# Key stacks placed by DMA: one ScalarE copy per key half, and the second half filled at step 40

**Profiler page.** One profiled execution on the slowest core, in us unless ns is written; L12 is line 12 of the kernel. 1 busy time (PEld: TensorE's weight loads), 2 busy tenths in 40 slices (PEclk: granted clock), 3 DMA queues, 4 the chain that ended last, 5 costly groups with the idle time before them and its releaser, 6 DMA issues.

```text
span 1242.7 us, 25307 instructions
## 1 busy us (share of the span) xinstructions
PE 1045.0 (84%) x6717; PEld 739.9 (60%) x6718; DVE 740.6 (60%) x1659; ACT 770.0 (62%) x1787; POOL 507.3 (41%) x922
## 2 busy tenths in 40 slices
PE   4648889999999999999997899999925683799990
PEld 3524445555555555555543788888823463799990
DVE  7757567666676776666763544434458891455545
ACT  3425767788787877887875455555536450566653
POOL 2038773333323323332324033333331477366663
PEclk9879999999999999999998999999976797899995
DMA  9941110000000000000012311111161111455526
GB/s 200 174 61 43 36 39 4 2 0 0 0 0 0 0 0 0 0 0 0 1 34 103 99 48 44 43 47 43 32 190 36 54 52 52 125 141 140 141 75 203
DMA packets 77048, 70.18 MB, mean 56 GB/s; under 512 B 8428, under 2 KB 63480, under 8 KB 76982
## 3 DMA queue, kind: packets, MB, share of 16 engines
q1 hardware_dynamic: 67462, 52.09, 17.8%
q0 software_dynamic: 8864, 16.94, 4.1%
q10 hardware_dynamic: 656, 0.34, 0.1%
HBM read 40.40 MB, written 30.31 MB: 57 GB/s over the span
## 4 chain that ended last, share of the span: by engine, by line
PE 66%; POOL 11%; ACT 6%; DMA 5%; issue 5%; DVE 4%; SPq 2%; ACTq 0%; POOLq 0%
PE psum L1473 11%; PE psum L1454 10%; PE psum L1414 10%; POOL sorted_rows L1596 8%; PE psum L1358 6%; PE psum L1315 5%; PE psum L1230 3%; PE psum L1437 3%; DMA bias_rows<-bias_p 3%; PE psum L1232 3%; PE psum L1231 3%; ACT pT L1139 2%; PE psum L1304 2%; ACT kz L1107 2%; PE psum L1417 2%
## 5 line engine op out<-in xcount | busy, mean ns | idle before, releaser
L810 DVE TENSOR_REDUCE mpart<-psum 128x4 f32<-128x512 f32 x576 | 364.0, 686 | 181.7 <-PE psum L1417 104.2
L1139 ACT ACTIVATE pT<-psum 128x512 f32<-128x512 f32 (+3 forms) x768 | 338.5, 500 | 132.4 <-PE psum L1473 125.2
L1473 PE MATMUL psum<-qm,kz 128*128 128x512 f32 (+2 forms) x768 | 289.5, 406 | 9.6 <-ACT pT L1139 8.6
L1680 POOL TENSOR_SCALAR_AFFINE_SELECT pT<-pT 128x128 f32<-128x128 f32 x512 | 150.3, 304 | 338.8 <-ACT pT L1139 333.3
L1414 PE MATMUL psum<-kz,qs 128*128 128x512 f32 x576 | 236.3, 425 | 20.0 <-ACT qs L1110 17.3
L1473 PEld LDWEIGHTS psum<-qm,kz 128*128 128x128 f32 x768 | 140.4, 191 | 75.9 <-ACT pT L1139 58.2
L1454 PE MATMUL psum<-pT,Vs 128*32 128x512 f32 (+3 forms) x1536 | 164.5, 500 | 16.6 <-POOL pT L1680 16.5
L1414 PEld LDWEIGHTS psum<-kz,qs 128*128 128x128 f32 x576 | 107.8, 189 | 116.7 <-DVE mpart L810 80.3
L1596 POOL DMA_INDIRECT sorted_rows<-rows,slot_i x128 | 126.2, 986 | 81.8 <-issue 36.2
L1618 POOL DMA_INDIRECT expert_rows<-yo,destf x71 | 68.9, 970 | 159.4 <-ACT yo L1012 154.2
L1628 POOL DMA_INDIRECT expert_rows<-pyo,destf x78 | 92.8, 1189 | 62.3 <-DVE pyo L734 47.7
(11 more groups left out here) (218 smaller groups left out, 1774.1 us busy)
## 6 DMA issues: line engine op xcount, KB each, us to landing
praw<-in_w SPq DMA_DIRECT2D x39, 256.0 KB
yback<-expert_rows SPq DMA_DIRECT2D x16, 512.0 KB, 7.4
sorted_rows<-pad_rows SPq DMA_DIRECT2D x1, 5070.0 KB, 59.2
px<-sorted_rows SPq DMA_DIRECT2D x39, 130.0 KB, 3.1
sorted_rows<-pad_rows SPq DMA_DIRECT2D x1, 4615.0 KB, 29.9
xg<-sorted_rows SPq DMA_DIRECT2D x71, 65.0 KB, 1.8
wst<-in_W SPq DMA_DIRECT2D x4, 1024.0 KB, 6.6
xres<-in_x SPq DMA_DIRECT2D x4, 512.0 KB, 8.5
```

The costliest lines, as they stand in the source:

```text
L810: nc.vector.reduce_max(mpart[:, :, i, jt], psum[:, bank, :].rearrange("p (j k) -> p j k", j=HPG), AX).then_inc(sem("ring_vec"), 1)
L1139: nc.scalar.activation(pT[:, (g % 4) * HPG + j, 0:width], psum[:, bank, skip:skip + width], ACT.Exp, scale=HD ** -0.5).then_inc(sem("exp_d ...
L1473: nc.tensor.matmul(psum[:, 4 + (NB * n + u) % SCORES, 0:width + skip], kz[n % 2][:, j, jt * P:(jt + 1) * P], qm[n % 2][:, q0 - skip:q0 + w ...
L1680: nc.gpsimd.affine_select(out=blk, in_=blk, compare_op=ALU.is_ge, fill=0.0, base=0, pattern=[[1, P]], channel_multiplier=-1).then_inc(sem( ...
```

**Timings so far.**

| | before |
| --- | --- |
| Time, median of 3 | 1244.93 us (1244.46 to 1246.55) |
| Profiled execution, its own time | 1244.88 us |
| Its span in the profile | 1242.7 us |
| TensorE busy | 1045.0 us (84%) |
| ScalarE busy | 770.0 us (62%) |
| VectorE busy | 740.6 us (60%) |
| GpSimd busy | 507.3 us (41%) |
| Masked copies into `kz` (L1107) | 128 of 688 ns, 77.6 us |
| Scores of phase B (L1473), first and last start | 104.6 and 682.9 us |

**Task.**

```python
q, k, v = (split_heads(lora_linear(xn, w, a, b)) for ...)   # (4, 16, 1024, 8)
scores = jnp.einsum('bhqd,bhkd->bhqk', q, k) / jnp.sqrt(8.0)
scores = jnp.where(causal, scores, -jnp.inf)
ctx = jnp.einsum('bhqk,bhkd->bhqd', jax.nn.softmax(scores, -1), v)
x = x + lora_linear(ctx, wo, ao, bo) + top2_experts(xn)
# second layer: x + gated recurrence(xn) + top2_experts(xn)
```

**Modification.** ScalarE copies a transposed key half once, into a new staging tile `kst`, and SyncE issues four DMAs that place its four blocks of 32 partitions in `kz`; the zeros elsewhere stay from the first two stacks, which ScalarE still writes with masked copies. The second half is now for iteration n + 2 and is filled at step 40, and the unit "m" 0 moves from step 41 to 42. `FRONT`, the list of units ahead of the first iteration, gets the second half too. The bank names in two lines are only respelt (`RING` is 4).

```diff
+        kst = [at(f"kst{i}", Z + 159744 + 2048 * i, [CHUNK], F32R) for i in range(2)]
...
-                if u == 6 and nxt:
-                    units.append((u, ("k", 1)))
...
-                if u in (41, 44) and nxt:
+                if u == 40 and nxt2:
+                    units.append((u, ("k", 1)))
+                if u in (42, 44) and nxt:
                     units.append((u, ("m", int(u == 44))))
...
-        FRONT = [(0, ("k", 0)), (0, ("q", 0)), (0, ("q", 1))]
+        FRONT = [(0, ("k", 0)), (0, ("k", 1)), (0, ("q", 0)), (0, ("q", 1))]
...
+            def key_stacks(n, turn):      # SyncE
+                if n < 0 or n + 2 >= NIT:
+                    return
+                for half in range(2):
+                    wait(sp, "ring_sca", upto(n, ("k", half)), PER_SCA, turn)
...
+                    wait(sp, "b_full", NB * n + (32 if half == 0 else NB), NB, turn)
...
+                    for j in range(HPG):
+                        r = slice(32 * j, 32 * j + 32)
+                        sp.dma_start(kz[n % 2][r, j, half * CHUNK:(half + 1) * CHUNK].bitcast(F32),
+                                     kst[half][r, :].bitcast(F32)).then_inc(sem(f"kz_in{half}"), 16)
+            attention_iterations(sp, key_stacks)
...
-                if kind == "k":           # ScalarE
-                    m = n + 2 if half == 0 else n + 1
-                    if m >= 2:
-                        wait(a, "b_full", NB * (m - 2) + (32 if half == 0 else NB), NB, turn)
+                if kind == "k" and n < 0:
                     for j in range(HPG):
-                        last = nc.scalar.activation(kz[m % 2][:, j, r], psum[:, bank, :], ACT.Copy,
+                        last = nc.scalar.activation(kz[n % 2][:, j, r], psum[:, bank, :], ACT.Copy,
                                                     scale=cst[:, C_HEAD + j:C_HEAD + j + 1])
+                elif kind == "k":
+                    if n >= 1:
+                        wait(a, f"kz_in{half}", 64 * n, 64, turn)
+                    last = nc.scalar.copy(kst[half][:], psum[:, bank, :])
...
                     if (i, jt) == (0, 0):     # TensorE, phase A
-                        count = upto(m - 2, ("q", 1)) if m - 2 >= -1 else len(FRONT)
+                        count = upto(m - 2, ("k", 1)) if m - 2 >= -1 else len(FRONT)
                         wait(pe, "ring_sca", count, PER_SCA, turn)
-                    if (i, jt) == (TPB // 2, TPB // 2):
-                        wait(pe, "ring_sca", upto(n, ("k", 1)), PER_SCA, turn)
+                        if m >= 2:
+                            wait(pe, "kz_in0", 64 * (m - 1), 64, turn)
+                    if (i, jt) == (TPB // 2, TPB // 2) and m >= 2:
+                        wait(pe, "kz_in1", 64 * (m - 1), 64, turn)
```

More of the change, by code:

```diff
@@ L484, in _ @@
             sp.dma_start(bz[0:3, :], bias_rows).then_inc(sem("bz_in"), 16)
+            def key_stacks(n, turn):
[3 more added lines that the diff above has]
+                    wait(sp, "ring_sca", upto(n, ("k", half)), PER_SCA, turn)
+                    if turn is not None:
+                        sp.sem_inc(sem("sync_waited"), 1)
+                    wait(sp, "b_full", NB * n + (32 if half == 0 else NB), NB, turn)
+                    if turn is not None:
+                        sp.sem_inc(sem("sync_waited"), 1)
+                    for j in range(HPG):
[3 more added lines that the diff above has]
+            attention_iterations(sp, key_stacks)
             sp.wait_ge(sem("ring_full"), all_upto(NIT - 2, ("m", 1)))
@@ L1137, in body @@
                         _, width, skip = b_columns(g)
-                        bank = 4 + (NB * n + u) % SCORES
+                        bank = RING + (NB * n + u) % SCORES
                         nc.scalar.activation(pT[:, (g % 4) * HPG + j, 0:width], psum[:, bank, skip:skip + width],
@@ L1425, in ring_fill @@
                 elif w[0] == "k":
-                    m = n + 2 if half == 0 else n + 1
-                    wait(pe, "tok_ready", m + 1, 1, turn)
-                    src = tk[m % 2][:].rearrange("p x r -> p (x r)")
+                    wait(pe, "tok_ready", n + 3, 1, turn)
+                    src = tk[n % 2][:].rearrange("p x r -> p (x r)")
                 elif w[0] == "q":
@@ L1472, in body @@
                         q0, width, skip = b_columns(g)
-                        nc.tensor.matmul(psum[:, 4 + (NB * n + u) % SCORES, 0:width + skip],
+                        nc.tensor.matmul(psum[:, RING + (NB * n + u) % SCORES, 0:width + skip],
                                          kz[n % 2][:, j, jt * P:(jt + 1) * P],
```

**Estimate beforehand.** The prediction took TensorE, busy 39.55 of 40.00 us, to bound the attention iterations. From 1244.9 us, -6.5 us in the iterations and +1.5 us at the start gave about 1239.9, rounded to 1239.5 us, range 1232 to 1246.

**Outcome.** The kernel now needs 1.0% more time.

| | before | after |
| --- | --- | --- |
| Time, median | 1244.93 us (1243.84 to 1249.16, 5 runs) | 1257.18 us (1256.49 to 1260.93, 5 runs) |
| Ratio to before | | 1.0102, 95% interval 1.0082 to 1.0122 |
| Profiled span | 1242.7 us | 1254.3 us |
| ScalarE busy | 770.0 us | 723.2 us |
| Instruction fetches on queue q14 | 33 | 58 |

A forecast was written before the change was run, and what follows sets the result against it.

The forecast's parts named there:

- ScalarE sheds some 3.6 us of each 35: Each attention iteration: two sets of four masked copies, 2.42 us each, become one copy each of about 0.6 us.
- The gain is the idle time of TensorE that the records show: Attention iterations behind the first two: 0.39 us idle at the start, perhaps 0.2 us near first-half copies; 5 to 8 us.
- the forecast mechanism: Start of an attention iteration: shorter ScalarE copies remove TensorE's idle time there, 0.39 us per iteration.
- The DMAs that place the keys stay hidden: Eight small added DMAs per iteration: first half copied about 9 us before it is read, second earlier still; no cost expected.
- The start costs 1.5 us: Start of attention: two additions of 2.42 us, but GpSimd gets its input up to 5 us earlier; about 1.5 us remains.
- Strongest way to the other side: Iteration ends lengthen by a 0.6 us copy, eating the gain; front keeps 4.8 us: about 1250 us; slower by over 0.2%: 0.14.
- its whole 4.8 us: Start of attention: 2.42 us more before any product and another 2.42 us before the first scores, none of it hidden.
- the sum: Whole kernel: -6.5 us for the iterations plus 1.5 us for the start, -5 us from 1244.9 us.

**Why the prediction was wrong.**

The main cause: the change shortened ScalarE's program ahead of its attention loop by nine instructions, and at the new place the loop's code is fetched again at each of its five returns. Each time ScalarE stands still for about 4.3 us (21.6 us in five pauses). TensorE then waits for it for 2.5 us (12.5 us in five waits) and, behind three of the five returns, runs at half clock (1.2 GHz) for 3.4 us. That makes about 2.9 us lost at a return with full clock and 4.3 us with half clock, 18.9 us in all. With nine instructions put back ahead of the loop, which only wait for what has long arrived, and all of the change kept, the kernel took 1233.96 us, 0.7% less than before (0.5 to 0.9%), where the change alone took 1257.18 us, 1.0% more. With 119 such instructions ahead of the old kernel's loop and nothing else changed, the fetches and pauses came there too, and it took 1267.43 us, 2.0% more.

The Trainium skill, "Runtime: NRT & Kernel Launch", section on instruction fetch mechanics, says that a taken branch whose target is not in the window of instruction memory forces a DMA fetch before execution can go on. The traces agree where the loop was slow: 25 more fetches, and pauses of 2.15 and 2.17 us around one loop return; at the old place the same returns had neither. The section also has instruction memory refilled in blocks of 16 KiB; the queue that grew here carried 0.27 MB in 33 fetches, about 8 KB each, so for this engine the measurement decides.

Point by point:

- *ScalarE sheds some 3.6 us of each 35, most of it off the path.* Right: each half is one copy of 585 ns instead of four in 2.42 us, and ScalarE lost 47 us of busy time.
- *The gain is the idle time of TensorE that the records show, 0.4 to 0.6 us in each of 13 iterations, 6.5 us in the sum.* The direction was right and the size too small, by about half. With the loop at its old place the iterations gained 12.2 us, about 0.9 us each (34.7 instead of 35.6 us). TensorE's busy time from 300 to 600 us rose from 296.24 to 300.00 us, which shows the forecast mechanism for 0.44 us of each 35. The rest does not show as idle time; that it lay within busy records, whose ends are modelled, is likely but not shown.
- *The DMAs that place the keys stay hidden.* Right: they land in 2.0 us, and TensorE has no wait on them in the steady iterations.
- *The start costs 1.5 us, because GpSimd gets its input earlier.* It cost about 3.1 us. GpSimd did start its build at 81.88 instead of 85.90 us, but later idled for 5.71 us until the first exponentials. About 1.4 us of the cost, an estimate from 2.8 us that two further such stretches cost in another run, is 3.4 us at half clock: the changed kernel has it at 152 to 156 us (mean granted clock 0.57), the kernel before keeps 1.00 from 104 to 192 us. With the loop at its old place and the first stack's second half filled behind the queries, the first scores came 2.4 us earlier, but two more stretches at half clock took that lead back by iteration 2, and the kernel took 1232.31 us, not clearly less than the 1233.96 us without this second edit.
- *Strongest way to the other side: the fill at step 40 lengthens each iteration's end, and the start of attention keeps its whole 4.8 us, giving 1250 us.* The time did end on that side, but not in that way: with the fill kept at step 40, moving the loop back made the kernel faster than before.
- **The step that failed is the sum, -6.5 us for the iterations and +1.5 us for the start.** It counted what the removed copies and the added DMAs do when they run, and nothing for the code that the change takes out of a program that holds a loop. The missing term was +18.9 us, larger than all the others.

The sum by what was measured: -12.2 + 3.0 + 18.9 = +9.7 us from the first masked copy to the last score product, and +0.5 us by which the bias came later in the profiled run. The remaining 1.4 us of the span's 11.6 us come behind the last score product; that part took between 559.5 and 563.7 us in the five profiles, and what sets it was not followed up.

How much of a loop stays loaded, and which places are good, the runs show only in part: loops of 355 and of 343 instructions ran without fetches from instruction 328 on, while the one of 343 at 319 and the one of 355 at 447 were fetched in every round. Other places were not tried.

**What to carry to other kernels.**

An edit that adds or removes instructions ahead of a long loop moves the loop to another place in the program, so ask of each changed engine whether its loop's returns stay free of fetches. The page of the profile and its waits show it: compare the number of packets on the instruction queues, and look for waits that end by "issue" as many times as the loop returns. Before a change is judged, put the loop at its old place by instructions that only wait for what has arrived, at a point where the engine waits anyway; here that turned 1.0% slower into 0.7% faster.

**What the hardware showed that was not expected.**

A shorter loop (343 against 355 instructions) became one that does not stay loaded: 25 more fetches at instruction 319, none at 328. The first return then cost ScalarE 4.45 us, in two pauses of about 2.15 us. TensorE stood still for 2.3 to 2.7 us at each of the five returns. Behind three of these gaps its granted clock fell to half for 3.4 us, behind the other two it did not, and the price of a return went from about 2.9 to about 4.3 us.
